# First mixture of an eight-stage kernel: gates set one low part later and turned one inward product later, with 2 and 4 idle passes in place of 6 and 9

## What was changed

In the first mixture (router "mlp"), VectorE sets the gates after the low part of unit 2 rather than of unit 1. TensorE turns the gates in step 6 rather than 5, ScalarE copies them in step 6, VectorE subtracts for their low rows at the start of its step 6, and, as `gate_at` and `gated_at` count from GT, the gate products of experts 0 to 6 move to steps 7 to 13 (from 6 to 12) and the multiplications of experts 0, 1 and 2 to steps 7, 8 and 9 (from 6, 7 and 8). The idle passes in front of the turning go from 6 to 2 and those in front of the first outward product from 9 to 4. The other two mixtures keep their order.

```diff
-        GT = {"mlp": 5, "sigmoid": 5, "logits": 4}[router]
+        GT = {"mlp": 6, "sigmoid": 5, "logits": 4}[router]
...
                 def gates_turned():
                     if not rms:
-                        self.keep_running(ps[bR if router == "mlp" else bG], 6)
+                        self.keep_running(ps[bR if router == "mlp" else bG], 2 if router == "mlp" else 6)
...
                     if k == LAG:
-                        self.keep_running(ps[bO[1]], {"mlp": 9, "sigmoid": 14, "logits": 12}[router])
+                        self.keep_running(ps[bO[1]], {"mlp": 4, "sigmoid": 14, "logits": 12}[router])
...
-                    if k == {"mlp": 1, "logits": 0, "sigmoid": 0}[router]:
+                    if k == {"mlp": 2, "logits": 0, "sigmoid": 0}[router]:
                         set_gates()
```

## The computation

```python
x = _layernorm(x + _L0_attn_ref(x, ...))
x = _layernorm(x + _L0_ffn_ref(x, L0_ffn_wg1, L0_ffn_bg1, L0_ffn_wg2, L0_ffn_w_in, L0_ffn_w_out))  # here
x = _layernorm(x + _L1_attn_ref(x, ...))
...
# _L0_ffn: E, H, K, G = (8, 256, 2, 32); a router of two layers, the two best experts of each token,
# their gates normalised; each expert is x -> gelu(x @ w_in[e]) @ w_out[e], and the outputs are
# added with the gates as factors.
```

## Where the time went without the edit

| what | value |
|---|---|
| median time of 3 runs | 450.76 us (450.76 to 450.88) |
| time of the profiled execution | 450.91 us |
| its span on the slowest core | 449.1 us (cores 448.3 to 449.1) |
| mean granted TensorE clock of the cores | 0.994 to 0.998 |
| busy TensorE, VectorE, ScalarE, GpSimd | 93%, 82%, 53%, 45% |
| stretch 54 to 61 us: busy TensorE, VectorE, ScalarE | 6.17, 6.56, 5.57 of 7.00 us |
| stretch 61 to 66 us | 4.99, 4.68, 3.33 of 5.00 us |
| stretch 66 to 79 us | 12.84, 11.41, 8.94 of 13.00 us |

### Profiler output for the unedited kernel

How to read it: one execution, slowest core, us unless ns; L and a number is a source line. 1 busy time by engine, 2 the same in 40 slices (tenths; PEclk the granted TensorE clock), 3 DMA queues, 4 the chain that set the end, 5 groups by cost and what they waited for, 6 DMA issues and landing times.

```text
span 449.1 us, 7011 instructions; the slowest of 8 cores (448.3 to 449.1 us)
## 1 busy us (share of the span) xinstructions
PE 417.1 (93%) x2406; PEld 318.0 (71%) x2406; DVE 369.3 (82%) x754; ACT 236.4 (53%) x429; POOL 204.3 (45%) x192
## 2 busy tenths in 40 slices
PE   9999999899999999999999999888889999999884
PEld 6887667768889898977888864232237788878663
DVE  4988698778988884369999867999987999977885
ACT  2451667234344442656888749556553677644222
POOL 1867045254444441605566531789851466440101
PEclk9999999999999999999999999999999999999999
DMA  5850300060000000126442004100002134000000
GB/s 146 266 164 2 93 1 1 7 197 1 1 0 1 3 1 0 48 95 133 115 134 56 1 8 143 40 0 0 1 2 90 50 95 107 1 3 2 1 2 23
DMA packets 11608, 22.87 MB, mean 51 GB/s; under 512 B 3282, under 2 KB 5940, under 8 KB 11508
## 3 DMA queue, kind: packets, MB, share of 16 engines
q1 hardware_dynamic: 10756, 19.48, 14.9%
q0 software_dynamic: 672, 2.79, 2.7%
q10 hardware_dynamic: 144, 0.15, 0.1%
HBM read 22.15 MB, written 0.26 MB: 50 GB/s over the span
## 4 chain that ended last, share of the span: by engine, by line
PE 60%; DVE 22%; ACT 8%; issue 5%; POOL 2%; POOLq 1%; DVEq 0%; ACTq 0%
DVE m_h L2283 6%; PE bank L1749 6%; PE bank L65 6%; PE bank L66 5%; PE bank L69 5%; ACT bank L2120 4%; PE bank L1117 4%; PE bank L1114 4%; PE bank L1113 4%; PE bank L394 3%; PE bank L659 3%; PE bank L1708 2%; PE bank L1782 2%; PE bank L1734 1%; PE bank L1681 1%
## 5 line engine op out<-in xcount | busy, mean ns | idle before, releaser
L1372 DVE TENSOR_TENSOR f_hl<-bank,f_hh 128x512 fp32r<-128x512 f32 x92 | 63.0, 688 | 2.5 <-DVE f_acc L1334 0.2
L1001 POOL TENSOR_TENSOR f_w_l<-f_w_in,f_w_h 128x1024 fp32r<-128x1024 f32 (+1 forms) x19 | 41.1, 2166 | 45.1 <-ACT f_w_h L1027 34.4
L394 PE MATMUL bank<-still 128*128 128x256 bf16 x395 | 51.9, 280 | 2.0 <-POOL still L434 1.1
L1363 DVE CAST f_hh<-bank 128x512 fp32r<-128x512 f32 x66 | 45.4, 688 | 3.9 <-ACT bank L1057 2.5
L394 PEld LDWEIGHTS bank<-still 128*128 128x128 bf16 x395 | 38.0, 100 | 12.4 <-issue 5.4
L1579 POOL TENSOR_TENSOR a_up_in<-a_up_in 128x256 f32<-128x256 f32 x32 | 23.9, 762 | 46.8 <-DVE a_up_in L1858 46.8
L2078 POOL TENSOR_TENSOR m_hc<-m_h,m_cs 128x512 f32<-128x512 f32 x31 | 39.2, 1270 | 9.8 <-DVE m_h L2283 9.5
L1014 POOL TENSOR_TENSOR f_acc<-f_acc,f_tmp 128x512 f32<-128x512 f32 x20 | 25.9, 1293 | 39.0 <-DVE f_tmp L1334 39.0
L2215 PE MATMUL bank<-m_hc,idF 128*128 128x512 f32 x64 | 35.4, 643 | 8.8 <-POOL m_hc L2078 8.5
L1057 ACT ACTIVATE bank<-bank 128x512 f32<-128x512 f32 x52 | 30.3, 584 | 21.1 <-PE bank L1117 21.0
L2283 DVE TENSOR_TENSOR_SCAN m_h<-bank,m_dbu 128x512 f32<-128x512 f32 x32 | 38.7, 1212 | 0.0
(11 more groups left out here) (412 smaller groups left out, 1088.6 us busy)
## 6 DMA issues: line engine op xcount, KB each, us to landing
f_w_in<-in_f_w SPq DMA_DIRECT2D x19, 512.0 KB, 5.3
a_up_in<-in_a_up SPq DMA_DIRECT2D x5, 512.0 KB, 7.2
f_w_in<-in_f_w SPq DMA_DIRECT2D x8, 256.0 KB, 4.6
f_sel<-in_f_sel POOLq DMA_DIRECT2D x3, 512.0 KB, 7.6
m_sel<-in_m_sel POOLq DMA_DIRECT2D x1, 1024.0 KB, 10.1
a_fw_in<-in_f_w SPq DMA_DIRECT2D x1, 576.0 KB, 4.9
a_cs<-in_a_cs SPq DMA_DIRECT2D x2, 256.0 KB, 7.6
a_wout<-in_a_wout SPq DMA_DIRECT2D x1, 512.0 KB, 10.9
```

What stands on the lines that cost most here:

```text
L394: self.nc.tensor.matmul(bank[:, 0:T], self.still[:, 0:P], self.still[:], start=not opened, stop=not opened)
L1001: pool.tensor_tensor(w_l[:, e % WR, :], w_in[:, e % RAW, :], w_h[:, e % WR, :].bitcast(F32), ALU.subtract).then_inc(w_low, 1)
L1363: v.tensor_copy(hh[:, k % HR, :], hidden).then_inc(h_high, 1)
L1372: v.tensor_tensor(hl[:, k % HR, :], hidden, hh[:, k % HR, :].bitcast(F32), ALU.subtract).then_inc(h_split, 1)
```

## Expected

TensorE and VectorE were taken to bound the first mixture together. The 0.9 us from fewer passes would not last; the later gate's 1.0 + 0.4 = 1.4 us would pass through the tail, giving 452.1 us, range 450.7 to 453.2.

## Measured

The edit cost 0.71% of the run time.

The changed kernel takes 454.10 us (median of 4 runs, 453.60 to 454.31) against 450.82 us of the kernel before in the same comparison (450.76 to 450.99): ratio 1.0071, 95% interval 1.0053 to 1.0088, so 3.28 us slower. The sign was forecast; the size (452.1 us, at most 453.2) was not.

What follows compares the result with a forecast made beforehand.

Steps and rivals of the forecast that it cites:

- The sign: Whole kernel: slower than the kernel before, by over 0.2% with chance 0.7.
- The fewer idle passes win nothing: First mixture, TensorE: nine idle passes fewer take 0.9 us from its queue, a gain that VectorE's pace does not let last.
- The later gate costs 1.4 us: First mixture: outward product of expert 2 starts 1.0 us later, that of expert 3 another 0.4 us, sum 1.4 us.
- the exception: First mixture: stops of 1.5 us with fewer idle passes might lower the granted clock from 1.00 for a while; near 453.5 us.
- slower still: Whole kernel: the outcome near 453.5 us if the granted clock fell from 1.00 for a while; no separate chance given.

## Review

### Why the forecast had the sign but not the size

The kernel got 3.28 us slower (454.10 against 450.82 us) for two reasons that add up: turning the gates one step later makes TensorE stand still twice (1.32 and 1.51 us), which costs 1.8 us by itself, and in and behind these stops the granted clock falls to its lower level on seven of eight cores, which costs another 1.3 to 1.5 us. The proof is one kernel: with 22 idle passes put into the two stops, and nothing else altered, the changed kernel took 452.80 us, 1.79 over the 451.01 us of the kernel before beside it, and the first mixture was equally long (33.14 to 33.18 us) on all cores.

- **The fewer idle passes win nothing.** Right. The forecast took nine passes, 0.9 us, out of TensorE's queue and expected VectorE's pace to swallow the gain. With nothing but the fewer passes, the kernel took 451.00 us against 451.01.

- **The later gate costs 1.4 us.** The forecast let the first gate product start 1.16 us later, the outward product of expert 2 1.0 us later and that of expert 3 another 0.4 us. The mechanism was right; the term was too small, 1.80 us on core 2, whose clock held. Counted on that core from the start of the router's second product, the first gate product moved from 11.87 us to 13.18 (1.31 us later), since the rounding and the low part of unit 5 ahead of the low rows took 1.44 us (59.49 to 60.93 us on VectorE's timeline), not 1.2: low part and low rows each start 0.72 us behind the operation ahead, where others of this size follow after 0.60. The first outward product of expert 2 moved from 14.01 to 15.19 us (1.18), that of expert 3 from 17.42 to 18.89 (1.47, of which 0.29 is new there). The last 0.33 us were left out of the sum. At that point the kernel before has four gate products behind it and the changed one three; the missing one, 0.23 us, still has to be made where TensorE has hardly a gap. With this term at 1.80 us alone the time would have been near 452.6 us, inside the range.

- **That TensorE's stop is a real cost** and not slack behind VectorE was shown by giving it work: with the inward product of unit 8 made inside the second stop the mixture shortened from 33.17 to 32.12 us on the cores whose clock held. That product also lets ScalarE and VectorE start earlier on unit 8, which is part of the 1.05 us.

- **The granted clock was held for the exception.** This is the step that failed. The forecast named it as the case for "slower still", at 453.5 us, and put the top of the range, 453.2 us, below it. The size that it gave to the clock, 1.4 us, was about what it costs; that it would fall at all was left out of the sum. The profile of the changed kernel shows it as the rule: 0.50 behind the stops on seven of eight cores, products 0.43 us apart instead of 0.23 on the slowest one for 13 products in a row (63.09 to 68.77 us: 5.68 us, where 13 at 0.23 are 3.0). The clock cost the seven cores 1.06 to 2.15 us. On the slowest one that is less than the 2.7 us by which the slowed products grew; part of the difference is that they fill waits that would come otherwise, such as the 0.24 us ahead of expert 3. As the time is that of the slowest core, it is enough that one core has it. The Trainium skill, in "TensorE: Matmul & The Clock Gate", section "What's actually happening", gives two states of this clock, 1.2 and 2.4 GHz, by how busy TensorE has lately been; the trace agrees, with 0.50 and 1.00 and the spacing of products near twice as long at 0.50.

- **What brings the clock down.** It isn't the nine passes taken away, which the forecast's exception had made part of the condition: with all fifteen back and the gate still late, the kernel took 453.98 us and seven cores lost the clock, with stops of 0.76 and 1.51 us. Nor is it the first stop alone: left at 1.32 us, with only the second filled, it left the clock at 1.00 on all cores (453.12 us), and in the kernel before and the changed one a single stop of 1.26 us near 180 us, in a later stage, left it at 1.00 on all cores too. The second stop is needed, and a shorter first one doesn't help: with the gates set early but turned late, 0.44 us in front of 1.57 us (and 0.81 us some 4 us earlier) lost it on seven cores. A shorter second one does: stops of 1.32 and 0.82 us, with unit 8 between them, lost it on three of eight. The kernel before and the one with only fewer passes, with one stop of 0.83 to 0.85 and of 0.96 to 0.99 us, lost it there on none. Each of these counts is from one profiled execution. Whether a stop of 1.5 us alone would be enough, where exactly it tips and why one core of the changed kernel kept its clock with the very same stops, these runs leave open. The same page of the Trainium skill (same section) says that the moment at which the clock changes differs from run to run of one kernel; that cores with equal stops here part into 33.17 and 34.23 us and more agrees with it.

- **Setting the gates one low part later** is not what costs: set early, but turned late, the kernel took 454.25 us, and its first mixture was 0.23 us longer (33.40 us against 33.17 on a core whose clock held). It is the step of the turning that places the low rows on VectorE and the gate on TensorE.

### What to carry to other kernels

When a product whose result will free a bank moves one step down, follow the chain to the product that waits for that bank. Here gate product, copy, multiplication and the next outward product came to stand with no other work of TensorE between them, and TensorE waited out the whole chain (2.01 us from the gate product to the outward product). Work that doesn't need the bank belongs there: the inward product of unit 8 took 1.05 us off the first mixture. When a forecast opens a stop on TensorE, price it twice, once as time and once as a lower clock behind it (here 1.8 and 1.3 to 1.5 us); with eight cores the chance that at least one loses its clock has to be taken, not that of a single core. Idle passes were worth their place inside the long stops, where they cost nothing; nine of them outside such stops could be left out without a change in the time.

### What the runs showed of the hardware that was not expected

- Two stops of 1.32 and 1.51 us with one product between them took the granted clock from 1.00 to 0.50 for 3.4 us on six cores of eight and for 6.8 us on one, most of it with TensorE busy again; the kernel lost 1.3 to 1.5 us by it, and 12 idle passes of about 0.11 us each in the second stop prevented it in the profiled execution on all cores.
- How many cores lost the clock followed the second stop and not the first: 0.44, 0.76 or 1.32 us in front of 1.5 to 1.6 us lost it on seven cores each time, 1.32 us in front of 0.82 us (with three more products between the two) on three, and 1.32 us in front of a filled one on none, in one profiled execution each.
- Equal programs with equal stops differ by core: the changed kernel's first mixture took 33.17 us on core 2, 34.23 to 34.43 on six cores and 35.32 on core 0, while in the kernel before the eight lay within 0.06 us of each other.
